# A graph attention stage: half of the local-number blocks made by ScalarE as an absolute difference

### What is the reference?

```python
def attention_layer(x, edge_idx, edge_weights, ...):
    src, dst = edge_idx
    lin_x = x @ W_lin.T + b_lin
    feat = jnp.concatenate([x[src], edge_weights, x[dst]], axis=1)
    h = jax.nn.relu(feat @ W_att1.T + b_att1)
    scores = (h @ W_att2.T + b_att2)[:, 0]
    m = jax.ops.segment_max(scores, src, num_segments=num_nodes)
    e = jnp.exp(scores - m[src])
    denom = jax.ops.segment_sum(e, src, num_segments=num_nodes)
    alpha = e / denom[src]
    msg = jax.ops.segment_sum(alpha[:, None] * lin_x[dst], src, num_segments=num_nodes)
    ...          # a gated update of x from msg
```

### What does the change do?

`C_kl` becomes f32, and the sign of its first two columns is turned (base minus node number). For visits 0 and 1 of the four, ScalarE computes the absolute value of (0..127 plus `C_kl`), so `C_N` holds 0 where they match and the distance, 1 or more, elsewhere. VectorE makes the block for visits 2 and 3 as before, with 256 columns for 512. One minus `C_N` is now clipped at zero (Relu for Identity) where `C_S` and `C_STb` are made, so these stay one-hot. A new semaphore `c_abs` tells when ScalarE's half is done; GpSimd, TensorE and ScalarE itself wait for it.

```diff
+BY_ACT = 2
...
-        C_kl = part(ring, CS * GV // 2, RING).bitcast(bf16).rearrange("p (s u) -> p s u", s=CS)
+        C_kl = part(ring, CS * GV, RING).rearrange("p (s u) -> p s u", s=CS)
...
                     after_c(pool, c_N, s, i, CS)
-                    g.tensor_tensor(C_kl[:, s, :], C_V[:, s, :, ROW_SRC], wbase[:, ds(n, GV)], ALU.subtract).then_inc(c_kl, 1)
+                    after_c(pool, c_A, s, i, CS)
+                    g.tensor_tensor(C_kl[:, s, 0:BY_ACT], wbase[:, ds(n, BY_ACT)], C_V[:, s, 0:BY_ACT, ROW_SRC], ALU.subtract).then_inc(c_kl, 1)
+                    g.tensor_tensor(C_kl[:, s, BY_ACT:GV], C_V[:, s, BY_ACT:GV, ROW_SRC], wbase[:, ds(n + BY_ACT, GV - BY_ACT)], ALU.subtract).then_inc(c_kl, 1)
...
             def tick(i, s, stages):           # ScalarE
+                if 0 in stages:
+                    after_c(act, c_kl, s, i, incs=2)
+                    after_c(act, c_MKt, s, i, CS)
+                    for u in range(BY_ACT):
+                        last = a.activation(C_N[:, s, u, :], iota_b[:, :], ACT.Abs, bias=C_kl[:, s, u:u + 1])
+                    last.then_inc(c_A, 1)
                 if 2 in stages:
...
                 if 0 in stages:
                     after_c(act, c_N, s, i)
+                    after_c(act, c_A, s, i)
                     after_c(act, c_ag, s, i, CS)
-                    a.activation(C_S[:, s, :, :], C_N[:, s, :, :], ACT.Identity, bias=ones[:, 0:1], scale=-1.0).then_inc(c_S, 1)
+                    a.activation(C_S[:, s, :, :], C_N[:, s, :, :], ACT.Relu, bias=ones[:, 0:1], scale=-1.0).then_inc(c_S, 1)
...
-                    a.activation(C_STb[:, s, :, :], four(bank_b[0], P), ACT.Identity, bias=ones[:, 0:1], scale=-1.0).then_inc(c_STc, 1)
+                    a.activation(C_STb[:, s, :, :], four(bank_b[0], P), ACT.Relu, bias=ones[:, 0:1], scale=-1.0).then_inc(c_STc, 1)
...
                 if 0 in stages:               # TensorE
                     after_c(pe, c_N, s, i)
+                    after_c(pe, c_A, s, i)
...
                 if 0 in stages:               # VectorE
-                    after_c(dve, c_kl, s, i)
+                    after_c(dve, c_kl, s, i, incs=2)
                     after_c(dve, c_MKt, s, i, CS)
                     after_c(dve, c_S, s, i, CS)
-                    v.tensor_tensor(C_N[:, s, :, :], iota_b[:, :].unsqueeze(1).to_broadcast([P, GV, P]),
-                                    per_group(C_kl[:, s, :], P), ALU.not_equal).then_inc(c_N, 1)
+                    n = GV - BY_ACT
+                    v.tensor_tensor(C_N[:, s, BY_ACT:GV, :], iota_b[:, :].unsqueeze(1).to_broadcast([P, n, P]),
+                                    C_kl[:, s, BY_ACT:GV].unsqueeze(2).to_broadcast([P, n, P]), ALU.not_equal).then_inc(c_N, 1)
```

More of the change, by code:

```diff
@@ L413, in build @@
         kept = sem("kept")
-        c_init, c_new, c_pen = sem("c_init"), sem("c_new"), sem("c_pen")
+        c_init, c_new, c_pen, c_A = sem("c_init"), sem("c_new"), sem("c_pen"), sem("c_abs")
         g_T, g_Tc, g_mm, g_t, g_v, g_n, g_x = (sem(f"g0_{k}") for k in ("T", "Tc", "mm", "t", "v", "n", "x"))
```

### Where does the old version spend its time?

The page is one execution under the profiler, slowest core; times in us unless marked ns, Lnnn a source line. Parts: engine busy times, 40 slices in busy tenths (PEclk is TensorE's granted clock), DMA queues, the critical chain, the costliest instruction groups (busy, mean ns, idle before and its releaser), DMA issues.

```text
span 7158.1 us, 172814 instructions
## 1 busy us (share of the span) xinstructions
PE 4965.4 (69%) x30075; PEld 3730.5 (52%) x30076; DVE 4621.1 (65%) x20342; ACT 1954.5 (27%) x5273; POOL 5095.4 (71%) x10449
## 2 busy tenths in 40 slices
PE   6444667666744666666666666665888888888887
PEld 3333444444633444444444444443777777777675
DVE  3777888888743653333333333333999999999997
ACT  4000000000000342222222222222555555555555
POOL 0677777777777467777777777776777777777775
PEclk9555555555555777777777777776888889888989
DMA  6433333333433134333333333333333333333333
GB/s 205 109 59 57 56 56 56 58 54 58 73 62 55 45 93 139 110 108 106 102 102 102 102 102 102 102 103 124 95 94 94 94 94 94 93 94 93 94 93 93
DMA packets 1140622, 649.02 MB, mean 91 GB/s; under 512 B 794817, under 2 KB 1044467, under 8 KB 1139700
## 3 DMA queue, kind: packets, MB, share of 16 engines
q1 hardware_dynamic: 1002212, 412.36, 23.8%
q0 software_dynamic: 137728, 233.30, 11.7%
q10 hardware_dynamic: 608, 2.55, 0.1%
HBM read 360.62 MB, written 311.42 MB: 94 GB/s over the span
## 4 chain that ended last, share of the span: by engine, by line
issue 19%; POOL 16%; PE 13%; DVE 6%; DMA 4%; ACT 3%; POOLq 2%; DVEq 1%; ACTq 0%; SPq 0%
PE banks L1331 8%; POOL rows_by_src L816 6%; DMA rows_by_src<-ring 3%; PE banks L1377 2%; ACT ring L1028 1%; DVE wide L1946 1%; POOL ring L877 1%; PE banks L1332 1%; ACT ring L1021 1%; POOL ring L861 1%; POOL ring L858 1%; DVE ring L1903 1%; PE banks L1319 1%; DVE wide L1951 1%; POOL ring L856 1%
## 5 line engine op out<-in xcount | busy, mean ns | idle before, releaser
L816 POOL DMA_INDIRECT rows_by_src<-ring x1760 | 1779.7, 1011 | 554.3 <-issue 480.0
L788 POOL DMA_INDIRECT wide<-msg_table,ring x1664 | 1650.2, 992 | 685.3 <-issue 468.3
L1331 PE MATMUL banks<-wide,ring 128*128 x3520 | 1313.3, 502 | 473.2 <-ACT ring L1021 364.5
L1245 PE MATMUL banks<-wide,ring 128*128 x3520 | 860.3, 426 | 533.5 <-DMA wide<-msg_table,ring 319.6
L1331 PEld LDWEIGHTS banks<-wide,ring 128*128 128x128 f32 x3520 | 764.0, 268 | 748.5 <-issue 702.5
L1245 PEld LDWEIGHTS banks<-wide,ring 128*128 128x128 f32 x3520 | 784.6, 328 | 612.8 <-issue 612.0
L1914 DVE COPY ring<-ring 128x4 f32<-128x4 f32 x440 | 81.8, 186 | 1229.4 <-DMA rows_by_src<-ring 1229.1
L1028 ACT COPY ring<-banks 128x416 f32<-128x416 f32 x880 | 402.3, 509 | 1463.9 <-PE banks L1332 1463.9
L1377 PE MATMUL banks<-wide,ring 128*128 x5328 | 719.8, 260 | 0.1
L1699 DVE TENSOR_TENSOR acc<-acc,banks 128x64 f32 x1760 | 389.6, 221 | 509.8 <-PE banks L1245 298.1
L1377 PEld LDWEIGHTS banks<-wide,ring 128*128 128x128 bf16 x5328 | 542.5, 108 | 122.8 <-issue 0.5
(11 more groups left out here) (322 smaller groups left out, 9769.2 us busy)
## 6 DMA issues: line engine op xcount, KB each, us to landing
wide<-rows_by_src SPq DMA_DIRECT2D x1776, 105.0 KB, 2.0
ring<-attr_turned SPq DMA_DIRECT2D x440, 128.0 KB, 2.4
attr_turned<-ring SPq DMA_DIRECT2D x416, 96.0 KB
rows_by_src<-ring POOLq DMA_INDIRECT x1760, 2.5
wide<-msg_table,ring POOLq DMA_INDIRECT x1664
ring<-attr_by_dst SPq DMA_DIRECT2D x208, 64.0 KB
attr_turned<-ring SPq DMA_DIRECT2D x208, 64.0 KB
attr_by_dst<-in_edge_attr_dram SPq DMA_DIRECT2D x1, 13281.2 KB
```

Of the source, the lines that this page charges most:

```text
L788: g.indirect_dma_start(out=A_g[:, b * GV + u, :], out_offset=None, in_=table[:, :], in_offset=bass.IndirectOffsetOnAxis(ap=A_idx[:, b * GV ...
L816: g.indirect_dma_start(out=rows_d[:, :], out_offset=bass.IndirectOffsetOnAxis(ap=B_pos[:, s, u:u + 1], axis=0), in_=B_row[:, s, u, :], in_ ...
L1245: last = mm(bank[s][:, u * HID:(u + 1) * HID], A_D[:, s, u, :], A_g[:, ds(r[u], 1), :].rearrange("p a k -> p (a k)"), start=True, stop=True)
L1331: mm(b, B_DT[:, t, u, :], qh[:, w, :].rearrange("p a k -> p (a k)"), start=True, stop=False)
```

### How long did it take before?

| | before |
|---|---|
| median of three runs | 7168.59 us (7157.16 to 7172.99) |
| profiled execution | 7159.88 us, span 7158.1 us |
| VectorE busy, 5800 to 6000 us | 186.10 us of 200 |
| TensorE busy, 5800 to 6000 us | 171.33 us of 200 |
| GpSimd busy, 5800 to 6000 us | 144.72 us of 200 |
| ScalarE busy, 5800 to 6000 us | 101.16 us of 200 |
| granted TensorE clock, 5800 to 6000 us | 0.92 of full speed |

### Faster or slower?

Change in run time: +5.4%.

The changed kernel takes 7550.92 us (7543.54 to 7557.94) against 7164.36 us of the kernel before in the same comparison: ratio 1.0539 (95% interval 1.0528 to 1.0551), slower by 387 us.

The account below looks back on a forecast made before the run. The prediction took VectorE as the bound before, then a GpSimd-ScalarE loop: 5.26 us summed, 5.1 to 5.2 with overlap, 0.5 to 0.6 us more in 444 ticks, 220 to 270 us, so 7400 us, between 7280 and 7480.

Parts of the forecast that it names:

- a loop inside one tick: GpSimd's local numbers, ScalarE's two blocks and score copies, GpSimd's in-order tick again: 0.5 to 0.6 us more per tick.
- The prediction's terms from the two subtractions to GpSimd's first split of the scores: Loop's first parts: subtractions 0.4 us, ScalarE's two blocks 0.65, score copies 0.49, step to GpSimd 0.08.
- GpSimd's way from the first split to the next local numbers: GpSimd's in-order tick, from the step after the score copies to its next local numbers: 3.64 us.
- The sum of 5.26 us: All parts of the loop through GpSimd and ScalarE in one tick, added with no overlap.
- an overlap of the instructions: In the loop the instructions overlap a little, which lowers 5.26 us to near 5.1 to 5.2 us.
- VectorE for the bound before: In the tick before the change VectorE looks like the bound: it idles little, its local-number block costs 690 ns.
- its block's shortening: VectorE's block with 256 of 512 columns should cost about 420 ns for 690, 0.27 us less per tick.
- the forecast's way to the other side: ScalarE's blocks fit wholly into its wait for VectorE's scores: 120 us go, giving 7050 us; chance of faster 0.09.
- a lower clock: TensorE may get a lower clock while it idles more; nothing was added for it.

### Why the direction was forecast right and the size too small

**The main cause, forecast and shown.** The changed kernel took 7551 us against 7164 us, 5.4 per cent longer. The prediction said that ScalarE's two blocks, put ahead of the score copies, close a loop inside one tick: GpSimd makes the local numbers, ScalarE the blocks, then the copies, then GpSimd runs through its tick to the next local numbers. That is what costs most. With the blocks moved behind the copies, all work kept, the kernel took 7282 us (ratio 1.0172 for 1.0539): 3.7 of the 5.4 per cent. With the blocks left in place but made from a constant, so that they wait for nothing of GpSimd, it took 7286 us (1.0176), the same within the intervals. It is thus the wait in that place, not ScalarE's work, that costs.

The Trainium skill (ScalarE: Activation LUTs, "What ACT_TABLE_LOAD costs") gives an activation with a bias read from memory as about 280 ns plus 0.833 ns a column, with about 93 ns overlap from one to the next. An estimate from that, for 128 columns, is 387 ns and a spacing of 294 ns; the trace agrees with 393 ns and 300 ns (0.60 us from the first of the two blocks to the copies behind them).

**The terms of the loop.** The prediction's terms from the two subtractions to GpSimd's first split of the scores summed to 1.62 us; measured 1.59 us. Two other steps of its sum failed, and they make up the miss of 151 us (7551 for 7400 us).
- GpSimd's way from the first split to the next local numbers was put at 3.64 us, read from one tick of the kernel before and taken to stay as it was. The mean over all ticks was 3.68 us before and is 3.86 us now. The reading from one tick was a small error; the larger one is that the stretch itself grew.
- The sum of 5.26 us was then lowered to 5.1 to 5.2 us for an overlap of the instructions. Most of its terms were read from start to start and held that overlap already, as the 1.59 us for 1.62 us show. The 7400 us stand for a tick of 5.12 us. Measured was 5.45 us, 0.33 us more: 0.14 us of it is this discount, 0.22 us GpSimd's way, less 0.03 us in the first terms. 0.33 us in 444 ticks is 147 us.

**Why GpSimd's way grew.** It has two parts. From the first split of the scores to GpSimd's product it became 0.10 us shorter; from the product to the next local numbers 0.28 us longer (2.17 for 1.89 us). In the changed kernel GpSimd's small subtractions behind its product fall beside VectorE's scores, and three of the four gaps between them are 0.23 to 0.25 us instead of 0.15; the four sum to 0.90 us for 0.61 us in the kernel before, where the scores met later GpSimd instructions. With the scores cut to 16 of 144 columns the four summed to 0.61 us again and the kernel took 7406 us, 145 us less, though VectorE had been waiting 1.04 us a tick and was off the loop. The Trainium skill (SBUF — State Buffer, "Who interferes with whom") states that a VectorE instruction with two inputs in SBUF contends with a GpSimd instruction that reads SBUF. The scores have two such inputs, and the trace agrees: GpSimd's subtractions take 0.27 to 0.29 us for 0.20 us, and their starts take the scores' own spacing, 0.23 us. VectorE's sums, with one input from PSUM and one from SBUF, ran beside the whole of GpSimd's product in the changed kernel, and it took 0.62 us, no more than the 0.64 us of the kernel before, where they ran beside 0.25 us of it.

**VectorE's gain was not there to lose.** The prediction took VectorE for the bound before and its block's shortening for 0.27 us a tick. That step failed too, though it did not enter the sum that gave the 7400 us. The instruction did shorten (690 to 425 ns). But the kernel before with this half block alone, and no new ScalarE work, took 7185 us against 7165 us: ratio 1.0027 (1.0018 to 1.0037), no gain and slightly slower. VectorE's idle time before its block and its accumulations and its longer scan took back 0.34 us a tick. The largest piece, 0.21 us, lies between the block and the first accumulation behind it, which began 0.78 us behind the start of the block in 227 of 300 ticks, against 0.76 us with the whole block. A load of window numbers into registers, 0.34 us long, started behind the start of the block in those ticks, and the accumulation needs it. Also, 105 of 305 blocks already waited for GpSimd before the change. For the same reasons the forecast's way to the other side, 7050 us if the blocks fit into ScalarE's wait, did not come: when they did fit, the kernel took 7282 to 7286 us, and with GpSimd's local numbers in one subtraction as well 7209 us, still no gain.

**GpSimd's second subtraction was counted in the loop, but costs outside it too.** With the blocks behind the copies, one subtraction in place of two brought the kernel from a ratio of 1.0172 to 1.0058. The last 0.6 per cent have no cause shown here. TensorE waits longer there for the local-number blocks (184.5 us in 299 ticks, 93.2 us in 305 before), which may or may not be on the path.

**TensorE's clock.** The prediction named a lower clock as possible and put nothing down for it. The granted clock in the stage fell from 0.87 (5300 to 6700 us) to 0.63 (5400 to 7200 us), and TensorE was busy 87 per cent of either stretch. Its work is not part of the loop of GpSimd and ScalarE. Only in 22 of 331 ticks does the trace put ScalarE's wait before its blocks down to TensorE's masks, 53.5 us in all, and in those the blocks began 0.31 us behind GpSimd's second subtraction, against 0.28 us in the others: under 1 us of the whole stretch. So in the changed kernel the clock does not show on the loop. Whether it has a part in the 0.6 per cent that stay open is not shown; a run that changes the clock alone was not made.

### What carries over to other kernels?

An instruction moved to an idle engine takes a place in that engine's order, and all that stands behind it there inherits its wait. Follow the ring from the producer of its input through the engine's program order back to that producer, and sum a whole turn: if it is longer than the tick, the idle time was no room. Sum it with means over many ticks, count an overlap once, and ask which instructions will newly run side by side, as a shifted order of events can lengthen them. Before crediting a shorter instruction on the busiest engine, look at how often that engine waits already at that point, and at whether the next instruction waits for its end or for something else; here a third of the ticks waited, in most the next instruction waited for a register load, and 0.27 us off gave nothing.

### What was not expected of the hardware?

- Small GpSimd subtractions of 128x4 start 0.15 us apart alone, and 0.23 us apart beside VectorE's 144-column scores with two inputs in SBUF, in step with these (0.23 us apart).
- TensorE's granted clock fell from 0.87 to 0.63 while its busy share stayed at 87 per cent: it did fewer matmuls (8.1 in a us, then 6.8), and each took longer (315 ns for 262 ns in the twelve products of each tick).
- VectorE's first accumulation began 0.76 to 0.78 us behind the start of the block ahead of it, whether that block took 0.69 or 0.42 us, where the 0.34 us load of its window numbers into registers started behind the start of the block.
